# A 17-tap convolution as polynomial products at seven points, and the gates around it rearranged

### What does this kernel compute?

```python
h = relu(layernorm(x))                                  # (16, 1024, 256), the "state"
c1 = relu(bn1(conv1d(h, conv1_w)))                      # width 1
x_conv = relu(bn2(conv1d(c1, conv2_w, pad=8)) + h)      # width 17
s = h @ w_se.T + b_se                                   # 3 columns
A = exp(-dist(s)) * adj
x_nmp = einsum('bnm,bmd->bnd', A, relu(h @ w_msg.T + b_msg))
gi = concat([x_conv, x_nmp]) @ w_ih.T + b_ih;  gh = h @ w_hh.T + b_hh
r = sigmoid(gi_r + gh_r);  z = sigmoid(gi_z + gh_z);  n = tanh(gi_n + r * gh_n)
out = x + (1 - z) * n + z * h
```

### What does the change do?

A group of four taps and the four phases are taken as two polynomials of degree three, whose product has seven coefficients. Its values at seven points (0, infinity, -1/2, 2, -2, 1, -1) are seven products of four taps each, and VectorE interpolates the coefficients from them in 23 steps per output half. The 17th tap becomes a product of its own (`first_tap`). The weights and the activations are evaluated at the points, the weights once ahead of the loop. The state is kept in fp32 beside its fp16 halves, so that VectorE no longer adds the low half separately. The products of the points 0 and infinity come first, the distances are woven in later, the gates of the first half are built operand by operand, the next graph's norm comes after the last splits and its transposes among the gates of the second half, and the PSUM banks are dealt anew. Of the diff only added and kept lines are shown; what they replace stands in the kernel above.

```diff
+    POINTS = 7
+    Z0, INF, MH, P2, M2, P1, M1 = range(POINTS)
+    F0, F2, F3, F1 = range(4)
+    POINT_SCALE = {Z0: WSCALE, INF: WSCALE, MH: WSCALE * 64 / 90, P2: WSCALE * 2 / 3, M2: WSCALE * 2 / 3,
+                   P1: WSCALE / 2, M1: WSCALE / 2}
     PLAIN = 6
     WCHUNK = 2 * -(-OFF_TAPS // (2 * PLAIN))
...
+    SPLITS = PLAIN + POINTS * C
+    EARLY = PLAIN + 2
...
+                    def eval_two(k):
+                        dve.wait_ge(w_eval, 5 * k + 1)
+                        if k > 0:
+                            dve.wait_ge(w_used, PLAIN + POINTS * (k - 1) + M2 + 1)
+                        nc.vector.scalar_tensor_tensor(w_even, slot(F2), 4.0, slot(F0), ALU.mult, ALU.add)
+                        nc.vector.scalar_tensor_tensor(w_odd, slot(F3), 4.0, slot(F1), ALU.mult, ALU.add).then_inc(w_temp, 1)
+                        dve.wait_ge(w_temp, 3 * k + 2)
+                        nc.vector.scalar_tensor_tensor(w_p2, w_odd, 2.0, w_even, ALU.mult, ALU.add).then_inc(w_eval, 1)
...
+                        nc.vector.scalar_tensor_tensor(w_m2, w_odd, -2.0, w_even, ALU.mult, ALU.add).then_inc(w_eval, 1)
...
+        BANK_HN, BANK_R, BANK_Z, BANK_IN = (6, 7), (4, 2), (5, 1), (3, 0)
+        BANK_CONV1 = BANK_Z + BANK_IN
+        BANK_MSG = (6, 7, 4, 2)
+        BANK_OUT = (6, 7, 4, 2)
         BANK_STACK = (6, 7)
         BANK_DIST = (6, 7)
...
+        BANK_NMP = (3, 0)
+        BANK_H = (6, 7)
         PIECES = H * T
...
+        PLACE = [{Z0: 5, INF: 1, M1: 5, P1: 1, M2: 3, P2: 0, MH: 4}, {Z0: 3, INF: 0, M1: 2, P1: 1, M2: 2, P2: 5, MH: 4}]
+        BANK_TAP = [(2, 2), (1, 5)]
+        MOVING = {Z0: 0, INF: 3, P1: XP1, M1: XM1, P2: XP2, M2: XM2, MH: XMH}
+        INNER = (M1, P1, M2, P2, MH)
+        FINISH = [(m, point) for m in range(C) for point in (Z0, INF)] + [(m, point) for m in range(C) for point in INNER]
+        PRODUCTS = len(FINISH)
+        COPIES = FINISH[0:4] + [(0, M1), (0, M2), (1, M1), (1, M2)]
+        SLOTS = {(0, Z0): 0, (0, INF): 1, (1, Z0): 2, (1, INF): 3, (0, M1): 4, (0, M2): 5, (1, M1): 4, (1, M2): 5}
+        STEPS = 23
...
+                def points_high(c):
+                    act.wait_ge(seq_eval, 6 * (2 * b + c + 1))
+                    nc.scalar.activation(seq_hi[:, c, XP1:XMH + 1, PAD:PAD + V], mix[:, 0:5, 0:V], ACT.Copy).then_inc(act_points, 1)
...
+                def product_copy(m, point):
+                    act.wait_ge(pe_c2, finished(b, m, point))
+                    if (m, point) == (0, Z0):
+                        act.wait_ge(pool_mlo, T * (b + 1))
+                    if (m, point) == (1, M1):
+                        act.wait_ge(c2_step, summed(b, 0, 2))
+                    if (m, point) == (1, M2):
+                        act.wait_ge(c2_step, summed(b, 0, 4))
+                    nc.scalar.activation(acts[:, SLOTS[m, point]], ps[:, PLACE[m][point], 0:V + 1], ACT.Copy).then_inc(act_prod, 1)
...
+                def points(c):
+                    base = 6 * (2 * b + c)
+                    x01 = evac[:, 2 * c].rearrange("p (f v) -> p f v", f=2)
+                    x23 = evac[:, 2 * c + 1].rearrange("p (f v) -> p f v", f=2)
+                    quarter = mix[:, 4:6, 0:V]
+                    wait(dve, seq_eval, base)
+                    wait(dve, sum_done, 2 * b + c)
+                    nc.vector.tensor_tensor(pair, x01, x23, ALU.add).then_inc(seq_eval, 1)
+                    nc.vector.scalar_tensor_tensor(quarter, x01, 0.25, x23, ALU.mult, ALU.add).then_inc(seq_eval, 1)
+                    dve.wait_ge(seq_eval, base + 1)
+                    nc.vector.tensor_tensor(mix[:, 0, 0:V], pair[:, 0], pair[:, 1], ALU.add)
+                    nc.vector.tensor_tensor(mix[:, 1, 0:V], pair[:, 0], pair[:, 1], ALU.subtract).then_inc(seq_eval, 1)
+                    dve.wait_ge(seq_eval, base + 2)
+                    nc.vector.scalar_tensor_tensor(mix[:, 2, 0:V], quarter[:, 0], 0.5, quarter[:, 1], ALU.mult, ALU.add)
+                    nc.vector.scalar_tensor_tensor(mix[:, 3, 0:V], quarter[:, 0], 0.5, quarter[:, 1], ALU.mult, ALU.subtract).then_inc(seq_eval, 1)
+                    dve.wait_ge(seq_eval, base + 3)
+                    nc.vector.scalar_tensor_tensor(pair, x23, 0.25, x01, ALU.mult, ALU.add).then_inc(seq_eval, 1)
+                    dve.wait_ge(seq_eval, base + 5)
+                    nc.vector.scalar_tensor_tensor(mix[:, 4, 0:V], pair[:, 1], -0.5, pair[:, 0], ALU.mult, ALU.add).then_inc(seq_eval, 1)
+                def points_low(c):
+                    dve.wait_ge(act_points, 2 * b + c + 1)
+                    nc.vector.tensor_tensor(seq_lo[:, c, XP1:XMH + 1, PAD:PAD + V], mix[:, 0:5, 0:V],
+                                            seq_hi[:, c, XP1:XMH + 1, PAD:PAD + V], ALU.subtract).then_inc(sum_done, 1)
...
+                s0, s1, s2, s3, s4, s5 = (mix[:, n] for n in range(6))
+                def at_one(m):
+                    if m == 0:
+                        dve.wait_ge(sum_done, 2 * (b + 1))
+                    else:
+                        after(0, STEPS)
+                    dve.wait_ge(pe_c2, finished(b, m, P1))
+                    dve.wait_ge(act_prod, copied(b, m, M1))
+                    step(nc.vector.tensor_tensor(s0, product(m, P1), held(m, M1), ALU.add))
+                    step(nc.vector.tensor_tensor(s1, product(m, P1), held(m, M1), ALU.subtract))
+                def at_two(m):
+                    dve.wait_ge(pe_c2, finished(b, m, P2))
+                    dve.wait_ge(act_prod, copied(b, m, M2))
+                    step(nc.vector.tensor_tensor(s2, product(m, P2), held(m, M2), ALU.add))
+                    step(nc.vector.tensor_tensor(s3, product(m, P2), held(m, M2), ALU.subtract))
+                def at_half(m):
+                    c0, c6 = held(m, Z0), held(m, INF)
+                    dve.wait_ge(pe_c2, finished(b, m, MH))
+                    step(nc.vector.scalar_tensor_tensor(s4, c0, 64 / 90, product(m, MH), ALU.mult, ALU.subtract))
+                    after(m, 3)
+                    step(nc.vector.tensor_tensor(s0, s0, c0, ALU.subtract))
+                    step(nc.vector.scalar_tensor_tensor(s2, c0, -1 / 6, s2, ALU.mult, ALU.add))
+                def ends_out(m):
+                    c6 = held(m, INF)
+                    after(m, 6)
+                    step(nc.vector.tensor_tensor(s0, s0, c6, ALU.subtract))
+                    after(m, 7)
+                    step(nc.vector.scalar_tensor_tensor(s2, c6, -32 / 3, s2, ALU.mult, ALU.add))
+                    step(nc.vector.scalar_tensor_tensor(s4, c6, 1 / 90, s4, ALU.mult, ALU.add))
                 def even_part(m):
...
+                    after(m, 9)
+                    step(nc.vector.scalar_tensor_tensor(s2, s0, -2 / 3, s2, ALU.mult, ALU.add))
+                    after(m, 10)
+                    step(nc.vector.scalar_tensor_tensor(s4, s0, 16 / 90, s4, ALU.mult, ALU.add))
+                    after(m, 11)
+                    step(nc.vector.scalar_tensor_tensor(s5, s2, -0.5, s0, ALU.mult, ALU.add))
+                    after(m, 12)
+                    step(nc.vector.scalar_tensor_tensor(s4, s2, -6 / 90, s4, ALU.mult, ALU.add))
+                def odd_part(m):
+                    after(m, 13)
+                    step(nc.vector.scalar_tensor_tensor(s0, s1, -1 / 3, s3, ALU.mult, ALU.add))
+                    after(m, 14)
+                    step(nc.vector.scalar_tensor_tensor(s4, s3, 24 / 90, s4, ALU.mult, ALU.add))
+                    after(m, 16)
+                    step(nc.vector.scalar_tensor_tensor(s4, s1, -40 / 90, s4, ALU.mult, ALU.add))
+                def third(m):
+                    after(m, 17)
+                    step(nc.vector.scalar_tensor_tensor(s3, s4, -5.0, s0, ALU.mult, ALU.add))
                     if m == 0:
...
+                        wait(dve, stored[1], 16 * b)
                     else:
                         dve.wait_ge(xc_done, 4 * b + 2)
...
+                at_one(0)
                 for j in range(PIECES):
                     weigh(j)
...
+                    if j == 1:
+                        at_two(0)
                     if j == 2:
+                        at_half(0)
+                    if j == 3:
+                        ends_out(0)
+                    if j == 4:
                         even_part(0)
...
+                    if j == 5:
                         odd_part(0)
...
                     if j == 6:
...
+                        third(0)
                     if j == 7:
...
+                        first_two(0)
+                    if j == 9:
+                        at_one(1)
+                    if j == 11:
+                        with_tap(0, 0)
                     if j == 13:
...
+                        with_tap(0, 1)
                     if j == 14:
...
+                        at_two(1)
+                at_half(1)
+                split_conv2(0, 0)
+                ends_out(1)
                 split_nmp(0)
                 split_nmp(1)
...
+                split_conv2(0, 1)
```

(157 more changed lines are left out.)

509 lines of the change are left out of this document (193 added, 316 removed).

### What did one profiled run look like?

How to read it: one execution, slowest core, us unless ns; L and a number is a source line. 1 busy time by engine, 2 the same in 40 slices (tenths; PEclk the granted TensorE clock), 3 DMA queues, 4 the chain that set the end, 5 groups by cost and what they waited for, 6 DMA issues and landing times.

```text
span 2371.7 us, 37965 instructions
## 1 busy us (share of the span) xinstructions
PE 2289.5 (97%) x15076; PEld 1498.7 (63%) x15188; DVE 1426.6 (60%) x3077; ACT 872.7 (37%) x1538; POOL 552.5 (23%) x481
## 2 busy tenths in 40 slices
PE   6599999999999999999999999999999999999998
PEld 5475665747567485766747576574756657475673
DVE  6874664738467374755638466563846647384653
ACT  4352433324343332433334243332524333243431
POOL 1031221303123131322303122130412213031220
PEclk9799999999999999999999999999999999999999
DMA  5220220302112030211203021120302103021110
GB/s 196 86 61 32 63 63 23 89 14 88 38 59 68 10 98 19 83 43 45 72 19 91 27 75 52 44 73 9 94 32 64 62 24 89 14 90 36 41 50 27
DMA packets 68776, 134.02 MB, mean 57 GB/s; under 512 B 8437, under 2 KB 12149, under 8 KB 68597
## 3 DMA queue, kind: packets, MB, share of 16 engines
q1 hardware_dynamic: 65958, 128.96, 17.5%
q10 hardware_dynamic: 2640, 2.62, 0.4%
HBM read 114.32 MB, written 17.24 MB: 55 GB/s over the span
## 4 chain that ended last, share of the span: by engine, by line
PE 83%; DVE 10%; issue 2%; ACT 2%; POOL 2%; DMA 0%; SPq 0%; DVEq 0%; ACTq 0%; POOLq 0%
PE ps L1410 34%; PE ps L1265 30%; PE ps L1358 14%; DVE a_hi L1240 2%; PE ps L1343 1%; DVE a_hi L1237 1%; DVE seq_lo L1000 1%; DVE E L1182 1%; POOL a_hi L825 1%; PE ps L1321 1%; POOL m_lo L814 1%; PE ps L1333 1%; PE ps L1278 1%; PE ps L1290 1%; PE ps L522 1%
## 5 line engine op out<-in xcount | busy, mean ns | idle before, releaser
L1410 PE MATMUL ps<-seq_hi,w_hi 128*128 128x256 f16 (+1 forms) x2560 | 699.2, 273 | 5.9
L1410 PE MATMUL ps<-seq_hi,w_lo 128*128 128x256 f16 (+1 forms) x2560 | 698.3, 273 | 0.0
L1410 PE MATMUL ps<-seq_lo,w_hi 128*128 128x256 f16 (+1 forms) x2560 | 698.1, 273 | 0.0
L818 POOL TENSOR_TENSOR a_lo<-E,a_hi 128x512 f16<-128x512 f32 x256 | 323.4, 1266 | 682.3 <-ACT a_hi L883 681.9
L876 ACT ACTIVATE E<-ps,nsq 128x512 f32<-128x512 f32 x256 | 176.0, 687 | 483.2 <-PE ps L1343 181.6
L1091 DVE SCALAR_TENSOR_TENSOR E<-E,adj 128x512 f32<-128x512 f32 x256 | 203.5, 805 | 227.8 <-ACT E L876 227.7
L825 POOL TENSOR_TENSOR a_hi<-h_hi,a_lo 128x512 f32<-128x512 f16 x64 | 85.7, 1340 | 930.1 <-ACT a_lo L944 930.1
L1410 PEld LDWEIGHTS ps<-seq_lo,w_hi 128*128 128x128 f16 x2560 | 250.3, 98 | 71.5
L1410 PEld LDWEIGHTS ps<-seq_hi,w_hi 128*128 128x128 f16 x2560 | 249.4, 97 | 47.9 <-DVE c2f L992 2.9
L1410 PEld LDWEIGHTS ps<-seq_hi,w_lo 128*128 128x128 f16 x2560 | 249.0, 97 | 32.3
L1230 DVE SCALAR_TENSOR_TENSOR a_lo<-ps,a_lo 128x512 f32<-128x512 f32 x64 | 44.3, 692 | 372.6 <-PE ps L1265 369.2
(11 more groups left out here) (189 smaller groups left out, 3669.3 us busy)
## 6 DMA issues: line engine op xcount, KB each, us to landing
adj<-in_adj_t SPq DMA_DIRECT2D x256, 256.0 KB, 2.7
xrow<-in_x SPq DMA_DIRECT2D x16, 512.0 KB
tr<-in_x SPq DMA_DIRECT2D x32, 256.0 KB, 3.0
out<-c2f SPq DMA_DIRECT2D x32, 256.0 KB, 2.2
out<-tr SPq DMA_DIRECT2D x32, 256.0 KB, 2.5
xrow<-in_x SPq DMA_DIRECT2D x16, 484.0 KB
c2f<-in_x SPq DMA_DIRECT2D x32, 242.0 KB
w_raw<-in_weights SPq DMA_DIRECT2D x8, 512.0 KB, 4.6
```

What stands on the lines that cost most here:

```text
L818: nc.gpsimd.tensor_tensor(a_lo[:, j % T], E[:, j % 2], a_hi[:, j % T], ALU.subtract).then_inc(pool_alo, 1)
L1410: ins = nc.tensor.matmul(ps[:, bank, at:at + width], w[:, col:col + P], v[:, k, s, a:a + width], start=(k == 0 and a == 0 and i == 0), sto ...
```

### How fast was the old version?

| | us |
|---|---|
| median of 3 runs (range) | 2374.63 (2372.83 to 2375.17) |
| the profiled execution, its own time | 2373.49 |
| its span | 2371.7 |
| busy: PE / PEld / DVE / ACT / POOL | 2289.5 / 1498.7 / 1426.6 / 872.7 / 552.5 |

### Did it help?

| | before | after |
|---|---|---|
| median (range) of 7 runs, us | 2374.75 (2372.83 to 2375.64) | 2390.72 (2387.97 to 2400.04) |
| profiled execution: its own time, span, us | 2373.49, 2371.7 | 2398.26, 2396.5 |
| mean granted TensorE clock | 0.988 | 0.968 |
| TensorE busy, us (matmul records) | 2289.5 (15076) | 2189.6 (13268) |

What follows compares the result with a forecast made beforehand. The prediction took TensorE to bound the kernel (busy 2289.5 of 2371.7 us). From 2374.6 us it took 159 of matmuls and added 35 (29 of new waits, 6 at the start): about 2250, within 2210 to 2295.

Steps and rivals of the forecast that it cites:

- The matmuls: Second convolution on TensorE: 144 fewer of 257 columns (15.1 us), 24 new of 512 (5.2 us) a batch; 159 us saved.
- New waits: Batch loop: adjacency pieces in a shorter matmul stretch, last interpolation before update gate, norm before first reset; 1.8 us a batch.
- The banks: PSUM banks: the last interpolation must end before the update gate may take its banks; within the 1.8 us a batch.
- The risk: Batch loop: serial interpolation and piece chain expose over 10 us a batch, so the kernel ends slower, to about 2390 us.
- serial interpolation: VectorE: 23 steps per half of the channels where 15 stood, about 0.42 us each; with related changes 4 us more a batch.
- piece chain: Sixteen adjacency pieces, each 0.8 us on VectorE, 0.7 on ScalarE, 1.3 on GpSimd through two buffers, in a shorter matmul stretch.
- The start: Ahead of the loop: more weight sums cost 6 us, where TensorE already waits 17.1 us.

### Why was the prediction wrong?

The forecast was a faster kernel, 2250 us, from 159 us less of matmuls, 29 us of new waits and 6 us at the start. It came out slower, 2390.7 us against 2374.8.

**The main cause.** The work left TensorE as forecast, but TensorE then waited 131.5 us in the batch loop, at three places that made it wait in no batch of the kernel before: ahead of the distance products (43.0 us), of the first-tap product (42.5) and of the second half of the message passing (46.0). Behind the last two it ran at half clock. With four buffers for the exponentials and two copies placed earlier on ScalarE, and all arithmetic unchanged, the changed kernel takes 2230.1 us, 6.1% less than before (ratio 0.9388, 0.9373 to 0.9404). So the fewer matmuls are worth about what was forecast, and the two-buffer ring and the late copies took 160.6 us back.

- *The matmuls: 105 ns each, 144 fewer and 24 new ones of 512 columns a batch, 159 us.* Right, to some 10 us. The trace of the changed kernel has 5376 of them for 7680, and the kernel with both repairs ends 145 us below the kernel before, although its loop begins about 11 us later and TensorE still waits 18.7 us for a copy before the first-tap product.
- *New waits: 1.8 us a batch, 29 us.* This is the step that failed. It was 8.2 us a batch, and the half clock came on top. The forecast had the single operations of an adjacency piece (0.8, 0.7 and 1.3 us, through two buffers) but worked out no rate at which the pieces can follow each other. ScalarE works in order and begins the exponential of the next piece before it splits this one, so exponential, split and GpSimd's split form one loop of 2.59 us a piece, in which the three take turns. Sixteen pieces need 41.4 us, and TensorE's own work in the shortened stretch lasts about 34. The old kernel's trace had the same step in it: where its exponentials are released by GpSimd they too begin 2.59 us apart. There TensorE asked for pieces more slowly, in the second half one for nine taps, six message-passing matmuls and a distance product, every 4.48 us, so it cost TensorE nothing. With four buffers the wait of the distances (43.0 us) went and that before the first tap fell from 42.5 to 18.6, and the kernel took 2290.4 us. What the remaining 18.6 us wait for was not tried.
- *The banks.* The copy that frees them was not in the forecast; of the banks it named only those of the update gate. The halves of the message passing had two banks each and now share two, so a copy on ScalarE stands between them, and that copy hung in program order on an addition on VectorE and through it on a late product of TensorE's own. It cost 46.0 us, whatever the number of buffers. Placed one piece earlier, with nothing else changed, the kernel took 2335.8 us.
- *The clock.* Not in the forecast either. The granted clock's mean fell from 0.988 to 0.968, since after the two long waits of each batch (2.7 us before the first tap, 2.9 us before the second half of the message passing) TensorE worked at 0.5 for some microseconds. With matmuls that nothing reads put into these two waits the mean was 0.987 and the time 2355.2 us, 35.5 us less.
- *The risk: if the serial interpolation and the piece chain expose over 10 us a batch, about 2390 us.* About this time came, but in part by luck: the new waits were 8.2 us a batch, of which the banks made 2.9, and only the half clock brought the loss above 10 us. The piece chain was named rightly, the interpolation was not the cause: with seven of the 23 steps of the first half cut to one column the kernel took 2397.7 us, no less than without the cut. VectorE's busy time grew by 9.2 us a batch (1426.6 to 1573.5 us in all) where the forecast had 4, but with both repairs it is higher still (1610.1) in the fastest of these kernels.
- *The start: 6 us more.* The first matmul of the loop's first convolution stood at 118.1 us and stands at 129.3, so 11 us. VectorE is busy 95.6 us ahead of it where it was 87.0, which fits the weight sums; this was read from the traces and not tried.

The profiled spans add up so: 24.8 us longer is 159 less of matmuls, 124 more of waits in the loop (131.5 and 7.1 new, against 14.4 gone), 11 at the start, and a rest of about 49. The clock fits this rest: the mean fell by 0.020 of 2396.5 us, 48 us, and the run with the useless matmuls gave 43.1 back in the profiled spans while the distances still waited. The sum closes to some 10 us only. In the timelines the matmuls of 257 columns start 0.110 us apart and not 0.105, which makes the matmuls worth some 171 us (an estimate: 2304 at 0.110 less 384 at 0.216), and a wait as counted here begins at the modelled end of the matmul before it and is short by some 0.16 us (2.66 us counted, where the first first-tap product starts 2.93 us behind a matmul of 0.110).

### What carries over to other kernels?

When the bottleneck engine gets shorter work, ask at what rate the engines beside it can feed it, and read that rate from the old trace where they were the ones that waited for each other: the step from one exponential to the next (2.59 us) and not the length of each operation. Count the pieces in flight by following each engine's program order, not by counting buffers. And where banks or buffers are shared anew, follow every copy that frees one through the in-order streams back to its first cause: here a bottleneck engine waited for itself, by way of two others.

### What did the runs show of the hardware?

- A wait of under 3 us on TensorE cost more than its length. Behind a wait of 2.9 us the first 512-column matmuls took 0.61 to 0.63 us in the timeline instead of 0.38, at a granted clock of 0.50 (the lower level, 1.2 GHz), and keeping the engine busy with useless matmuls over two such waits a batch gave 35.5 us back. The Trainium skill, "TensorE: Matmul & The Clock Gate", section "HAM oscillation — how this bites in real kernels", describes a kernel whose waits for data throw it to the lower clock again and again; the trace agrees in kind, here with waits for another engine's copy.
- A step on VectorE whose two inputs lie in SBUF, begun just after GpSimd's split of a piece, took 1.38 us instead of 0.41, and cut to one column it still took 1.11 us instead of 0.15. The Trainium skill, "SBUF — State Buffer", section "Who interferes with whom", says that a VectorE instruction with two SBUF inputs contends with a GpSimd instruction that reads SBUF, since its second input comes through the shared read interface, and it calls this contention an exclusive lock. The trace agrees with that: in one batch the one-column step began at 1018.41 us, behind a split that began at 1018.29, and the two ended together, at 1019.52 and 1019.51. It adds to VectorE's busy time (1573.5 us), but did not set the kernel's time: with both repairs VectorE is busy for 1610.1 us, and the kernel takes 2230.1 us.
